# Another order of the work ahead of an expert FFN, and two groups of gates spread by TensorE

### What does this kernel compute?

```python
# 1: attention; xs is x shifted by one step in the sequence
k = (x * tmk + xs * (1 - tmk)) @ Wk.T + bk;  v = (x * tmv + xs * (1 - tmv)) @ Wv.T + bv
r = silu(x * tmr + xs * (1 - tmr)) @ Wr.T + br
#    per step, per channel:
t = max(u + k, w); e1 = exp(-w - t); e2 = exp(u + k - t)
a = e1 * a + e2 * v;  b = e1 * b + e2;  wkv = a / b
x = layernorm(x + (wkv * r) @ Wo.T + bo)
# 2: the second WKV: keys are x, values are ctx, kept in a stable form
q, p = decayed sums of exp(k) and exp(k) * ctx
y = (p + exp(u + k) * ctx) / (q + exp(u + k))
x = layernorm(x + y)
# 3: experts
probs = softmax(x @ router_w.T); rw, sel = top_k(probs, 8); rw = rw / sum(rw)
acc = sum over e of (silu(x @ wg[e]) * (x @ wu[e])) @ wd[e] * gate[e]
x = layernorm(x + acc)
```

### What was edited?

Many calls trade places in the blocks of the four engines. Beside that:

- DVE sets `fall` alone, ahead of `diff(1)`. `keepw` is filled by POOL, and the inputs of `fall` are the first that POOL computes.
- ACT loads the table of Silu at the start, ahead of any wait.
- The residual of the second WKV is added to the product in PSUM by two matmuls with minus half the identity, ahead of `center_y`, where eight matmuls with the centering matrix stood. The output of `norm1` has no mean to take off.
- `center_x(2)` and `center_x(3)` move from FFN steps 2 and 3 to just before the first `sums`.
- `weigh1(2)` and `times_r(2)` move from FFN step 0 to before it, those of unit 3 from step 2 to step 1.
- The gates of groups 0 and 1 of the first half are spread by TensorE: a 0/1 matrix `pick` times `gateT`, then a copy by ACT. The six other groups, and all of the second half, go through HBM as before.

```diff
+            def add_x1(u):                       # was center_x1: through(..., cen, ...)
+                pe.wait_ge(s["x1"], CH * (u + 1))
+                pe.wait_ge(s["cen"], 2 + CH)
+                for c in range(CH):
+                    mm(pc(bank(u, "o"))[:, c, :], halfI[:, :],
+                       unit(u).x1[:, UNIT_SEQS * c:UNIT_SEQS * (c + 1), 1:PAD], start=(c == 0), stop=False)
+            def near_gates(gr):                  # TensorE
+                if gr == 0:
+                    pe.wait_ge(s["kept_v"], CH)
+                pe.wait_ge(s["pick"], NEAR)
+                pe.wait_ge(s["gateT"], 1)
+                for t in range(0, HT, UT):
+                    last = mm(ps[:, 2 + gr, t:t + UT], pick[:, gr, :], gateT[:, t:t + UT],
+                              start=True, stop=True)
+                last.then_inc(s["near_ps"], 1)
+            def near_gates(gr):                  # ScalarE, in FFN step 0 after router_out(0)
+                act.wait_ge(s["near_ps"], gr + 1)
+                nc.scalar.activation(gates[:, 0, gr, :], ps[:, 2 + gr, :], ACT.Copy).then_inc(s["near"], 1)
...
 TensorE, the order
             project_k(0)
             project_v(0)
+            project_k(1)
+            project_r(0)
             fold_out()
             center_x(0)
-            project_r(0)
-            project_k(1)
             project_v(1)
-            pe.wait_ge(s["wo"], 2)
-            project_r(1)
             center_x(1)
             project_out(0)
             variance(0, 0)
-            project_k(2)
+            project_r(1)
+            project_r(2)
+            add_x1(0)
             project_out(1)
             variance(0, 1)
-            project_v(2)
-            center_x1(0)
-            project_k(3)
-            center_x1(1)
-            project_r(2)
-            project_v(3)
+            project_r(3)
             center_y(0)
             variance(1, 0)
-            project_r(3)
+            add_x1(1)
+            project_k(2)
+            project_v(2)
+            route(0, range(TH // 2))
             center_y(1)
             variance(1, 1)
-            route(0)
+            project_k(3)
+            project_v(3)
+            route(0, range(TH // 2, TH))
...
             up(0, 0, 0, 0)
             up(1, 0, 0, 0)
+            turn_gates(0)
+            pe.wait_ge(s["kept_v"], 2 * CH)
+            up(0, 1, 1, 0)
+            near_gates(0)
+            near_gates(1)
+            up(1, 1, 1, 0)
+            center_x(2)
+            center_x(3)
             pe.wait_ge(s["zeros"], 1)
+            pe.wait_ge(s["gateT"], 1)
             sums(0, start=True, stop=False)
-            turn_gates(0)
-            pe.wait_ge(s["kept_r"], 2 * CH)
-            up(0, 1, 1, 0)
-            up(1, 1, 1, 0)
...
 VectorE, the order
             mix(0, 1)
+            set_fall()
             diff(1)
             mix_kv(1)
             mix_r(1)
-            set_tiles()
             scans1(0)
             invert1(0)
             weigh1(0)
             times_r(0)
             scans1(1)
-            invert1(1)
+            invert1(1, [0])
+            norm1(0)
+            invert1(1, [1])
             weigh1(1)
             times_r(1)
-            mix_kv(2)
-            norm1(0)
-            norm1(1)
             scan_q(0)
             denominator2(0)
             value_ee(0)
             scan_p(0)
-            mix_kv(3)
             numerator2(0)
-            scan_q(1)
-            denominator2(1)
             rden2_error(0)
             num2_newton(0)
             quotient2(0)
+            norm1(1)
+            mix_kv(2)
+            scan_q(1)
+            denominator2(1)
+            norm2(0)
             value_ee(1)
             scan_p(1)
             numerator2(1)
             rden2_error(1)
             num2_newton(1)
             quotient2(1)
-            norm2(0)
+            rest_x2(0)
+            mix_kv(3)
             relus1(2)
-            rest_x2(0)
+            scans1(2)
             norm2(1)
+            router_a(0)
+            rest_x2(1)
             relus1(3)
-            rest_x2(1)
-            router_a(0)
-            scans1(2)
             router_b(0)
             invert1(2)
             scans1(3)
+            weigh1(2)
+            times_r(2)
...
 ScalarE, the order
+            act.preload_act_table_set("silu_and_others")
             silu_r(0)
             exp_ln()
...
             relus1(1)
             exps1(1)
+            keep_wo()
             silu_r(1)
             exp_ln()
             square1(0)
             first_rstd(0, 0)
-            square1(1)
-            first_rstd(0, 1)
+            keep_r(2)
             act.wait_ge(s["ew"], EW)
             exps2(0)
+            square1(1)
+            first_rden2(0)
+            first_rstd(0, 1)
+            upper_w(0, 0, 1)
+            square2(0)
+            keep_r(3)
             exps2(1)
+            first_rstd(1, 0)
+            first_rden2(1)
+            upper_x2(0)
             keep_k(2)
...
```

More of the change, by code:

```diff
@@ L56, in build @@
         cen = sb("cen", [P, CH, DIM])
+        halfI = sb("halfI", [P, P])
         wo = sb("wo", [P, CH, DIM])
@@ L111, in build @@
         gateT = sb("gateT", [EXPERTS, HT])
+        pick = sb("pick", [EXPERTS, 2, P])
         gates = sb("gates", [P, HALVES, GROUPS, HT])
@@ L136, in bank @@
                 return 4 * u + {"k": 0, "v": 1, "r": 2, "o": 3, "ln": 0}[what]
-            return {"k": 2, "v": 1, "r": 2}[what] + 4 * (u - 2) if what in "kvr" else u
+            return {"k": 1, "v": 2, "r": 2}[what] + 4 * (u - 2) if what in "kvr" else u
         def pc(b):
@@ L149, in build @@
         s_wp = [sem(f"wp{i}_in") for i in range(2)]
-        names = """consts pads zeros cen ew tiles wo_ps wo dx rmixed silu_r kvmixed k_proj v_proj r_proj
+        names = """consts pads zeros cen ew fall keepw wo_ps wo dx rmixed silu_r kvmixed k_proj v_proj r_proj
             kept_k kept_v kept_r relu_k e2 e1 e1z e2v num1 den1 rden1 wkv y1 o_proj kept_z x1 xs
             ek ee ekv ev q_scan p_scan den2 num2 lnd rd0 td hd yn z2 x2 x2h x2l
-            logits top shifted ex zsum rz probs best marked chosen csum rcs gate gateT_ps gateT
+            logits top shifted ex zsum rz probs best marked chosen csum rcs gate gateT_ps gateT near_ps near pick
             w_hi w_lo g u silu sw h hh hl down out z3 mean3 cen3 sq3 var3 lnv3 r03 r0sq3 vr3 rn3
@@ L167, in need @@
                 eng.wait_ge(sm, n)
-        EW, TILES_SET = 30, 3 * CH
+        EW = 30
+        NEAR = 2
         block = es.enter_context(nc.Block())
@@ L196, in spread_gates @@
                 sp.wait_ge(s_rows, 16 * (hf + 1))
-                for gr in range(GROUPS):
+                for gr in range(0 if hf else NEAR, GROUPS):
                     sp.dma_start(gates[:, hf, gr, :],
@@ L225, in exp_of_w @@
                 done = itertools.count(1)
+                pool.wait_ge(s_vec, 16)
+                nc.gpsimd.tensor_scalar(xwp[:, :], vec[:, XW, :], 0.0, -1.0, ALU.max,
+                                        ALU.mult).then_inc(s["ew"], 1)
+                pool.wait_ge(s["ew"], next(done))
                 def times(out, a, b):
@@ L234, in affine @@
                     pool.wait_ge(s["ew"], next(done))
-                pool.wait_ge(s_vec, 16)
+                nc.gpsimd.tensor_tensor(xup[:, :], vec[:, XU, :], xwp[:, :],
+                                        ALU.subtract).then_inc(s["ew"], 1)
+                pool.wait_ge(s["ew"], next(done))
                 nc.gpsimd.tensor_scalar(ew_s[:, :], vec[:, XW, :], 0.0, -100.0, ALU.min,
@@ L251, in exp_of_w @@
                     times(ew, ew, ew)
[L252 to L256, removed]
+                for c in range(CH):
+                    g_ = slice(UNIT_SEQS * c, UNIT_SEQS * (c + 1))
+                    nc.gpsimd.tensor_scalar(keepw[:, g_, 1:PAD], keepw[:, g_, 1:PAD], ew[:, c:c + 1], None,
+                                            ALU.add).then_inc(s["keepw"], 1)
             seg = lambda t_: t_.rearrange("p c (b s) -> p (c b) s", s=STEPS)
@@ L268, in shift_x1 @@
                 if u == 0:
-                    pool.wait_ge(s["tiles"], TILES_SET)
+                    pool.wait_ge(s["fall"], 2 * CH)
                 pool.wait_ge(s["x1"], CH * (u + 1))
@@ L288, in _ @@
             exp_of_w()
+            pool.wait_ge(s_eye, 16)
+            for gr in range(NEAR):
+                nc.gpsimd.tensor_scalar(pick[:, gr, :].rearrange("e (i g) -> e i g", g=EG),
+                                        ident[0:EXPERTS, EG * gr:EG * (gr + 1)].unsqueeze(1).to_broadcast(
+                                            [EXPERTS, IG, EG]), 1.0, 0.0, ALU.mult,
+                                        ALU.add).then_inc(s["pick"], 1)
             shift_x1(0)
@@ L391, in square1 @@
                 un, op = unit(u), pc(bank(u, "o"))
+                act.wait_ge(s["wo"], 2)
                 act.wait_ge(s["o_proj"], u + 1)
@@ L430, in router_out @@
                     act.wait_ge(s_rows, 16)
```

(98 more changed lines are left out.)

### What did one profiled run look like?

One profiled execution on the slowest core, in us unless ns is written; L12 is line 12 of the kernel. 1 busy time (PEld: TensorE's weight loads), 2 busy tenths in 40 slices (PEclk: granted clock), 3 DMA queues, 4 the chain that ended last, 5 costly groups with the idle time before them and its releaser, 6 DMA issues.

```text
span 347.3 us, 3849 instructions
## 1 busy us (share of the span) xinstructions
PE 293.5 (85%) x1206; PEld 232.6 (67%) x1206; DVE 220.3 (63%) x344; ACT 169.8 (49%) x280; POOL 116.7 (34%) x99
## 2 busy tenths in 40 slices
PE   0994748674869999888899798999999999999972
PEld 0883537563658887666678676888778788888851
DVE  4899489808996255788952978636643844454443
ACT  0845064327225386574547473635457545544323
POOL 6600163103012246635332423425442554444200
PEclk9998787876769999999999989999999999999997
DMA  6700001100072112221213131583322142224001
GB/s 186 279 0 1 2 2 45 45 0 0 9 276 83 52 59 63 73 69 72 87 45 93 45 91 46 181 252 97 106 71 91 54 130 91 92 91 151 0 0 60
DMA packets 13120, 27.71 MB, mean 80 GB/s; under 512 B 1520, under 2 KB 4208, under 8 KB 12976
## 3 DMA queue, kind: packets, MB, share of 16 engines
q1 hardware_dynamic: 12576, 27.27, 24.6%
q10 hardware_dynamic: 528, 0.24, 0.3%
HBM read 26.32 MB, written 1.18 MB: 79 GB/s over the span
## 4 chain that ended last, share of the span: by engine, by line
PE 44%; DVE 13%; ACT 10%; issue 4%; DVEq 0%; ACTq 0%
PE ps L1126 25%; PE ps L1137 13%; PE ps L1056 3%; DVE ps L820 2%; DVE sg L814 2%; ACT hh L448 2%; PE ps L1237 2%; ACT L443 2%; DVE hl L826 1%; ACT L451 1%; ACT ps L443 1%; DVE slot L676 1%; DVE slot L756 1%; DVE slot L727 1%; ACT whi L439 1%
## 5 line engine op out<-in xcount | busy, mean ns | idle before, releaser
L262 POOL TENSOR_TENSOR wlo<-raw,whi 128x768 fp32r<-128x768 f32 x48 | 93.7, 1954 | 169.1 <-ACT whi L439 169.1
L1126 PE MATMUL ps<-x2h,whi 128*128 128x512 f32 x192 | 79.0, 411 | 5.4 <-DVE sg L814 3.7
L1126 PE MATMUL ps<-x2l,whi 128*128 128x512 f32 x192 | 77.8, 405 | 0.0
L448 ACT ACTIVATE hh<-ps 128x512 fp32r<-128x512 f32 x48 | 28.6, 596 | 75.5 <-DVE ps L820 75.5
L1126 PE MATMUL ps<-x2h,wlo 128*128 128x512 f32 x192 | 62.1, 406 | 1.2 <-POOL wlo L262 1.2
L820 DVE TENSOR_TENSOR ps<-ps,sg 128x512 f32<-128x512 f32 x48 | 33.4, 695 | 45.5 <-PE ps L1126 45.2
L826 DVE TENSOR_TENSOR hl<-ps,hh 128x512 fp32r<-128x512 f32 x48 | 33.1, 689 | 36.5 <-ACT hh L448 36.2
L439 ACT ACTIVATE whi<-raw 128x768 fp32r<-128x768 f32 x48 | 40.3, 839 | 31.6 <-PE ps L1137 27.1
L1126 PEld LDWEIGHTS ps<-x2h,whi 128*128 128x128 f32 x192 | 37.3, 194 | 15.2 <-issue 4.5
L1126 PEld LDWEIGHTS ps<-x2h,wlo 128*128 128x128 f32 x192 | 37.0, 194 | 10.9 <-POOL wlo L262 2.0
L1137 PE MATMUL ps<-hh,whi 128*128 128x512 f32 x96 | 39.8, 415 | 4.9 <-DVE hl L826 4.9
(11 more groups left out here) (137 smaller groups left out, 358.8 us busy)
## 6 DMA issues: line engine op xcount, KB each, us to landing
raw<-in_experts SPq DMA_DIRECT2D x48, 384.0 KB, 3.0
gates<-gate_rows SPq DMA_DIRECT2D x16, 256.0 KB, 4.0
x<-in_xT SPq DMA_DIRECT2D x4, 256.0 KB, 6.3
ctx<-in_ctxT SPq DMA_DIRECT2D x1, 1024.0 KB, 10.0
wp<-in_wproj SPq DMA_DIRECT2D x1, 768.0 KB, 7.8
out<-dx SPq DMA_DIRECT2D x1, 512.0 KB, 3.6
out<-dx SPq DMA_DIRECT2D x2, 256.0 KB, 2.4
wp<-in_wproj SPq DMA_DIRECT2D x1, 256.0 KB, 6.4
```

The costliest lines, as they stand in the source:

```text
L262: nc.gpsimd.tensor_tensor(wlo[i % SLOTS][:, :], raw[i % 2][:, :], whi[i % SLOTS][:, :].bitcast(f32), ALU.subtract).then_inc(s["w_lo"], 1)
L448: nc.scalar.activation(hh[i][:, :], ps[:, 5 + 2 * i, :], ACT.Copy).then_inc(s["hh"], 1)
L1126: last = mm(ps[:, 4 + 2 * i + which, :], part[w_][:, a:a + P], x_[:, k, hf * HT:(hf + 1) * HT], start=(m == 0), stop=(m == len(parts) - 1))
```

### How fast was the old version?

| What | Value |
|---|---|
| time, median of 3 runs | 348.49 us (348.31 to 349.58) |
| the profiled execution's own time | 349.12 us |
| its span | 347.3 us |
| PE busy | 293.5 us (85%) |
| DVE busy | 220.3 us (63%) |
| ACT busy | 169.8 us (49%) |
| POOL busy | 116.7 us (34%) |
| mean granted clock of TensorE | 0.935 |

### What was predicted before the run?

Up to the FFN no engine was full, and VectorE's idle time was taken to set the time there. 348.5 - 15 (first product with gates earlier) - 5 (first FFN steps) - 0.5 (residual additions) = 328.0 us, range 321.5 to 335.5.

### Did it help?

Change in run time: -4.3%.

The changed kernel took 333.43 us (median of 4 runs, 333.05 to 334.75), beside 348.40 us for the kernel before (4 runs). The ratio is 0.9571, with a 95% interval of 0.9536 to 0.9607. That is 15.0 us less; 328.0 us was forecast, with a range of 321.5 to 335.5. The profiled execution took 333.73 us, its span is 331.9 us.

A forecast was written before the change was run, and what follows sets the result against it.

The forecast's parts named there:

- The place: Up to the FFN: no engine is full, VectorE carries most work and idles 19.3 of 80 us from 20 to 100 us.
- What removes the idle time: Second WKV up to the FFN: unit 0 runs ahead, its scans filling VectorE while TensorE and ScalarE do unit 1; 14 us gained.
- The idle time that was left: VectorE up to the FFN: about 5 of 19.3 idle us remain, mostly variance round trips and ScalarE waiting on projections.
- The start: Kernel start: setting the tiles leaves VectorE's path and the Silu table is loaded early, about 2 us gained.
- The products of unit 2: VectorE just before the FFN: two products of unit 2 now stand ahead of the gates and cost about 1.4 us.
- Gates through TensorE: Start of the FFN: spreading gates through TensorE keeps the transfer off VectorE's path to the first gates product; no size given.
- The first FFN steps: FFN steps 0, 2 and 3: half of step 2's 4.86 us of matmuls, the same in step 3, and unit 2's products leave; 5 us.
- The smaller residual addition: Two smaller residual additions save TensorE some 2.6 us, but where FFN steps wait for other engines; counted as 0.5 us.

### Why was the prediction right in direction and range, and 5 us too low?

The kernel became 15.0 us faster, from 348.40 to 333.43 us; 328.0 us was forecast. The main cause is that VectorE no longer stands idle in the stretch up to the FFN: from 20 to 80 us its idle time fell from 18.0 to 7.8 us, and its first multiplication by gates, which the FFN waits for, came at 85.46 instead of 97.91 us. A good part of that idle time came from TensorE's queue, where matmuls that VectorE's next work needed stood behind projections of later units. Two moves, tried on the kernel before, gave 8.3 of the 15.0 us together. One lets unit 0 run ahead of unit 1. The other takes a projection of unit 3 out of TensorE's queue from just ahead of the centering of unit 1 that the path needs. In the changed kernel no projection holds that centering up: those ahead of it are done while VectorE still works on unit 1, and TensorE then waits 4.99 us for VectorE.

**The place.** The prediction said that VectorE's idle time up to the FFN sets the end there and that unit 0 running ahead removes it. The place was right. With only unit 0 put back behind unit 1 on VectorE and ScalarE in the changed kernel, the time was 341.6 us, 8.2 us slower. VectorE waited 6.5 us for unit 1's variance again, and 4.2 us in a wait that the kernel before did not have; so the 8.2 us are what the changed order loses without this part, and not the part's gain by itself.

**What removes the idle time.** Here the account was incomplete: it gave 14 us to unit 0 alone. Unit 0 run ahead alone on the kernel before gave 1.9 us (346.8 us). Unit 1's quotient, the output of its second WKV, was ready 4.8 us earlier, but the centering that needs it stood behind a projection of unit 3 that waited for ScalarE, and started only 1.2 us earlier. With just that projection moved behind the centering as well, the time was 340.2 us, 8.3 us below the kernel before. That one move without unit 0 ahead gave 4.7 us (343.8 us). The prediction did not name these places in TensorE's queue; that the rest of the new order clears them was luck as far as its account goes. The Trainium skill says in "Perfetto Trace Analysis", section Optimization Strategy, to find the gaps of the engine that one optimizes for, the semaphore that it waits on there and the instruction that will update it. The traces here agree, with one step more: in the kernel before, VectorE's gap of 9.33 us that ended at 78.87 us names ScalarE, ScalarE had waited 6.68 us for TensorE, and TensorE for its own queue's head.

**The idle time that was left, the first mis-sized term.** The forecast left 5 of 19.3 us. From the start of the scans to the first product 8.2 us were left, so 11.2 us were gained here and not 14.3. The largest piece of the rest, 2.99 us, was the wait for unit 2's exponentials, which stood on ScalarE behind a square that waited for TensorE. With the two calls swapped it was 1.19 us, and the time 331.3 us.

**The start.** Tiles off VectorE's path and the early table load were put at 2 us. VectorE came to its first scans at 17.31 instead of 18.30 us, 1.0 us earlier. Part of the rest is the input: the first subtraction waited for `x` until 6.98 us instead of 6.40. Without that the term would be 1.6 us.

**The products of unit 2.** They were put at 1.4 us ahead of the first gates, and stand there in the trace at 84.10 and 84.85 us, right before it. The work as a whole did not grow by them: from the start of the scans to the first product VectorE was busy 60.0 us, and 60.3 before. So against the forecast 3.1 us were missing in the idle time and 1.0 at the start, and 1.7 came back in the work. This is why the first product came at 85.46 us and not at 83.

**Gates through TensorE.** It was said to keep the transfer off the path, with no time of its own. With all gates through HBM the kernel took 334.2 us, and VectorE waited 0.68 us for them. So the transfer was nearly hidden in either case; a gain here can't be told from none.

**The first FFN steps, the second mis-sized term.** The forecast was 5 us for centerings and products out of steps 0, 2 and 3. It took the 4.86 us of centering and projection on the chain in step 2 as removable by half, and the same again in step 3. The trace shows 2.7 us, from the first product to the first `down` (8.2 us before, 5.5 after), and the centerings have hardly a part in it: with them alone put back into steps 2 and 3 that stretch was still 5.6 us, and the time rose by 1.2 us. What got shorter was TensorE's own time. It did `up`, centering and projection of step 2 in 7.4 us before and in 4.7 us in that run, at a granted clock of 0.52 against 1.00 over `up` and centering. VectorE's work between the product and `down` got shorter as well, from 6.5 to 5.2 us, by the two products of unit 2 that had stood there. An estimate from these rows: the clock alone would have given 1.6 us, as VectorE comes next at 6.6 us behind the product, and the products the other 1.1. In step 3 the centering cost its 1.7 us when put back. But with it gone the variance ahead came 5.75 us after the first `down` instead of 4.5, behind ScalarE's squares, and these behind two products of unit 3 that the change had put into step 1; only 0.3 us of step 3 was won.

**The smaller residual addition.** It was put at 2.6 us of TensorE's work for two units, and at 0.5 us of the time. The two matmuls in place of eight are not what the trace has: it shows 4 records in 1.03 to 1.13 us in place of 8 in 1.89, so nearer to 1.6 us for two units. TensorE waited for VectorE behind each of them, 2.23 and 4.99 us, so none of it is seen in the time up to the FFN. Behind the first `down` all that is left is 0.3 us.

**What stays open.** Between the 340.2 us of the two moves on the kernel before and the 333.4 us of the whole change lie 6.8 us. In the profiles 5.3 us of it lie ahead of the first product (90.75 against 85.46 us) and 1.5 between it and the first `down` (7.0 against 5.5). With the two moves alone unit 0's quotient was ready at 45.05 us, but its centering stood behind five projections of units 2 and 3 and started at 61.61 us; VectorE then waited 5.40 us for unit 0's variance and 2.54 us for ScalarE's copy of its output, which stands behind a square of unit 1. In the whole change that centering starts at 44.63 us, the copy stands ahead of that square, and both waits are gone. That they make most of the 5.3 us is argued from these waits; no run took them apart.

### What carries over to other kernels?

When an engine's idle time is to be filled by another order of work, follow each wait through the queues of all engines, not only to the engine it names: a call at the head of a queue that waits for something of a later unit holds everything behind it. Here moving one such call gave 4.7 us alone and 6.6 us on top of the larger reordering, which alone gave 1.9. A duration on the chain of waits isn't yet what its removal gives. Look up what ends next beside it, and at which clock TensorE ran there, before it is put into a sum.

### What did the runs show of the hardware?

TensorE's matmuls on a path with waits also ran at the low clock. In the kernel before, `center_y(1)` took 3.02 us at 71.35 us and the eight matmuls before it 3.78 us, after a wait of 2.19 us, with a granted clock of 0.50 over those eight; in the run with only the projection of unit 3 moved behind it the same centering took 1.99 us at 65.63 us, after a wait of 0.80 us, at a granted clock of 1.00. In the changed kernel `center_y(1)` waits 4.99 us and then takes 3.78 us, at a granted clock of 0.50 over these. So the level was 1.2 GHz where it took 3.78 us and 2.4 GHz where it took 1.99. The Trainium skill gives 1.2 GHz as the idle and 2.4 GHz as the busy clock, in "TensorE: Matmul & The Clock Gate", section What's actually happening; the factor of 1.9 between 3.78 and 1.99 us fits that. So the better order also gained by the clock: 1.0 us in this centering in the run with the one call moved, and 2.7 us of TensorE's time in FFN step 2, where `up`, centering and projection took 7.4 us before and 4.7 us with the centerings put back into the changed kernel.

An operation of VectorE with two inputs in SBUF took 0.69 us alone and 2.29 us while GpSimd subtracted a tile of weights. In the kernel after, the first row is GpSimd's, the second VectorE's in unit 1; the third is the same operation in unit 0:

```profile
56.34 1.93 POOL L270 TENSOR_TENSOR wlo<-raw,whi 128x768 fp32r<-128x768 f32 x1 [3.21 <-ACT whi L458]
56.52 2.29 DVE L781 TENSOR_TENSOR slot<-slot,slot 128x512 f32<-128x512 f32 x1
...
42.43 0.69 DVE L781 TENSOR_TENSOR slot<-slot,slot 128x512 f32<-128x512 f32 x1 [0.71 <-ACT slot L402]
```

The Trainium skill says in "GPSIMD Engine Reference", section Key points, that GpSimd shares its SBUF interfaces with VectorE and contends with instructions of two SBUF inputs. The trace agrees, with 1.6 us lost for 1.93 us of GpSimd's work. The kernel before has it too: one product of 128x512 took 2.25 us at 84.97 us, beside a subtraction of GpSimd from 83.86 to 86.67, and 0.66 us at 96.07 us, where GpSimd stood still.
